# The third attention's routing of batch 0 one query tile later, and GpSimd's scatter pieces re-dealt, in a one-core FFN-attention-FFN kernel

## The chip, the cores and the metric

The kernel runs on one core of a Trainium2 chip. The metric is the device time of one execution in microseconds (us), lower is better. A "profiled execution" is one run recorded by the hardware profiler; its own time stands beside the medians of plain runs below.

## What is computed

The input x is 4 batches of 1024 rows of 128 float32 values. The kernel adds three sublayers to it:

```
x = x + 0.5 * ffn(layernorm(x))        # mixture of 8 experts, the top 2 of 8 by router logits
x = x + attn(layernorm(x))             # softmax(q1 k1) - lam * softmax(q2 k2), times v, then an RMS norm
x = x + 0.5 * ffn(layernorm(x))

logits = tgt @ Wr.T + br;  top_v, top_i = top_k(logits, 2);  top_w = softmax(top_v)
h = relu(tgt @ W1[e].T + b1[e]);  o = h @ W2[e].T + b2[e]   # for the two experts e of each row
ffn = layer_norm(tgt + sum over the two of top_w * o)
```

Rows are sent to their experts: in the second FFN each row is scattered, twice, to a place in an array sorted by expert in device memory, and the FFN reads that array in blocks of 128 rows.

## The kernel before, in words

Everything is written out by hand, engine by engine: each engine has its own program, in the order in which it runs, and semaphores join them. TensorE (PE) multiplies, ScalarE (ACT) does exponentials and copies, VectorE (DVE) reductions and adds, GpSimd (POOL) small column work and all indirect DMAs, SyncE (SP) the plain DMAs.

There are four attentions, one per batch; "the third attention" is that of batch 2, "the fourth" of batch 3. An attention has 8 query tiles of 128 rows (`for i in range(TB)`), numbered 0 to 7 here. For one tile:

- PE `scores` (L962 to L964, 12 matmuls: two score maps of 128x1024).
- DVE `maxima` (L1837, two reductions of a score map each), and then `difference` of the tile before (L1844, which subtracts the second softmax from the first).
- ACT `probabilities` (L788, two exponentials, each released by its maximum). The scores of the next tile wait for the first exponential, because they write the same banks.
- POOL `ratio` (L571, L572), which waits for both exponentials and which `difference` waits for.
- PE `turn` (L1152, transposes of the difference of tile i-2) and `values` (L1171, the product with v for tile i-3). The turns of tiles 5, 6 and 7 stand behind the tile loop.

The routing of the second FFN runs inside the attentions. The third attention routes batch 0 and the fourth batch 1, each in two DVE steps: `choose` (L1503 to L1514: the two best experts of each row, as one-hot maps and counts `cnt`) and `place` (L1522 to L1546: the slot of each row). Between them PE runs `prefix` (L1056, L1057, "the ranks' products", two matmuls on `cnt`) and ACT `gap` (L691, one exponential). `choose_tile(b)` and `place_tile(b)` give the query tile in which they stand: 3 and 5 in the third attention, 0 and 2 in the fourth. When `place` has written the slots (L1546), POOL may `scatter` (L499) the 16 pieces of that batch, one indirect DMA each. POOL's program deals the pieces out over the tiles, behind `ratio`.

Three other things share these tiles. At tile 3 of the third and fourth attention DVE adds the second half of the values of the batch before to x and takes the statistics of a layer norm (`add_values` L1825, L1334, L1340), and POOL then makes the reciprocal root (`rstd`, L479 to L482). ACT normalises rows of the batch before (`make_rows`, L649) in tiles 5 and 6 of the third attention. After the third attention's loop PE transposes the next batch (`turn_xn`, L1104), which waits for ACT's copy of the turn of tile 5 (L765), and that copy stands on ACT behind the first exponential of tile 7.

The second FFN starts when all 32 pieces of batches 0 and 1 have landed: SP waits for `rows_sent`, then loads the first blocks (L388), and PE transposes them (L1067) and multiplies (L1074, L1084).

Of the kernel before, what the change touches and what calls it, by code (L numbers as in the profile page):

```python
# [30 lines left out]
def macaron_kernel(nc, x_in, w_q12, w_k12, w_v, lq1, lk1, lq2, lk2, Wr, br, W1, b1, W2, b2, gamma, beta, out):  # L31
    BATCHES, S, D = x_in.shape
# [5 lines left out]
    PAIRS = 2 * TB  # L38
# [21 lines left out]
    with ctx:  # L60
# [9 lines left out]
        def bank(i, a=0, b=512):  # L70
            return banks[:, i * 512 + a:i * 512 + b]
# [157 lines left out]
        def routed(a):  # L229

            return a - BATCHES + GB
# [25 lines left out]
        def rows_of(b):  # L257

            return row_places[b % 2]
# [64 lines left out]

        def choose_tile(b):

            return 0 if b == BATCHES - 1 else 3

        def place_tile(b):

            return 2 if b == BATCHES - 1 else 5

        def wait_apart(eng, *waits):


            for sem, v in waits:
                eng.wait_ge(sem, v)
            eng.sem_inc(went_by, 1)
# [99 lines left out]
        def _(pool):  # L438
# [54 lines left out]
            def scatter(p, b, pieces=range(2 * TB)):  # L493

                if pieces[0] == 0:
                    wait_apart(pool, (slots_ready, GB + b + 1), (rows_copied, b + 1))
                for i in pieces:
                    j, k = i // 2, i % 2
                    pool.indirect_dma_start(rows[b // GB], bass.IndirectOffsetOnAxis(slot_v[:, b, j, k:k + 1], 0),  # L499
                                            rows_of(b)[:, j, k, :], None).then_inc(rows_sent[b % 2], 16)  # L500
# [66 lines left out]
            def ratio(b, i):  # L567

                c = slice(i, i + 1)
                wait_apart(pool, (p_ready, 2 * (TB * b + i) + 2))  # L570
                steps.then(pool.tensor_tensor(cc[:, c], l2[:, c], minus[:, :], ALU.pow))  # L571
                pool.tensor_scalar(cc[:, c], cc[:, c], l1[:, c], nlam[:, 0:1], ALU.mult, ALU.mult).then_inc(cc_ready, 1)  # L572

            n = BATCHES + 3
            for b in range(BATCHES):
                last, after = b > 0, b < BATCHES - 1
                for i in range(TB):
                    if last and i == 2:
                        value_scale(b - 1, 1)
                    ratio(b, i)  # L580
                    if i == TB - 1:
                        value_scale(b, 0)
                    if b == 0 and i == 1:
                        rstd(BATCHES + 2)
                    if after and i == (2 if b else 4):
                        rstd(n)
                        n += 1
                    if last and i == 3:
                        rstd(n)
                        n += 1  # L590
                    if b < 2 and i == 6:
                        rstd(n)
                        n += 1
                    if b == 0 and i < 5:
                        gather(2, ((4, 5, 6), (7, 8, 9), (10, 11), (12, 13), (14, 15))[i])
                    if b == 0 and i >= 6:
                        gather(3, range(2 * i - 12, 2 * i - 10))
                    if b == 1 and i < 5:
                        gather(3, (range(4, 7), range(7, 10), range(10, 12), range(12, 14), range(14, 16))[i])
                    if b == 2 and i >= 5:  # L600
                        scatter(1, 0, (range(3), range(3, 7), range(7, 10))[i - 5])
                    if b == 3 and i < 2:
                        scatter(1, 0, (range(10, 14), range(14, PAIRS))[i])
                    if b == 3 and 2 <= i < 6:
                        scatter(1, 1, (range(2), range(2, 5), range(5, 9), range(9, 13))[i - 2])
                    if b == 3 and i == TB - 1:
                        scatter(1, 1, range(13, PAIRS))
            assert n == 4 * BATCHES - 1, n
# [3 lines left out]
            for s in range(SLOTS):  # L612
# [3 lines left out]
                if ROWS_AT <= s < ROWS_AT + TB:  # L616
                    i = 2 * (s - ROWS_AT)
# [341 lines left out]
        def _(pe):  # L959
# [92 lines left out]
            def prefix(a):  # L1052

                pe.wait_ge(cnt_ready, routed(a) + 1)
                pe.wait_ge(lg_read, routed(a) + 1)
                pe.matmul(bank(7, 0, G), upper[:, :], cnt[:, :], start=True, stop=True)  # L1056
                pe.matmul(bank(7, G, 2 * G), ones[:, :], cnt[:, :], start=True, stop=True).then_inc(prefix_ps, 1)  # L1057
# [106 lines left out]
            def values(b, i):  # L1164

                t = TB * b + i
                pe.wait_ge(dT_sb, t + 1)
                if t:
                    pe.wait_ge(ss_ready, t)
                for k in range(TB):  # L1170
                    ins = pe.matmul(bank(6, 0, D), dT[t % 2][:, k * P:(k + 1) * P], vb[:, k * D:(k + 1) * D], start=(k == 0), stop=(k == TB - 1))  # L1171
                ins.then_inc(o_ps, 1)

            def attention(b):
                last, after = b > 0, b < BATCHES - 1
                a = BATCHES + b - 1
                for i in range(TB):
                    scores(b, i)
                    if b > 1 and i == 0:
                        logits(a - 1)  # L1180
                    if last and i == 0:
                        turn(b - 1, TB - 1)
                        values(b - 1, TB - 2)
                    if last and i == 1:
                        values(b - 1, TB - 1)
                    if i == 1:
                        multiply_Wv(b)
                    if b > 1 and i == choose_tile(b) + 1:
                        prefix(a - 1)
                    if 2 <= i < TB - 1:  # L1190
                        turn(b, i - 2)
                    if 3 <= i < TB - 1:
                        values(b, i - 3)
                    if last and not after and i == 5:
                        turn_rows(a, 0)
                    if last and not after and i == 6:
                        turn_rows(a, 1)
                turn(b, TB - 3)
                if not after:
                    logits(a)  # L1200
                values(b, TB - 4)
                if after:
                    turn_xn(b + 1)
                    values(b, TB - 3)
                    if last:
                        turn_rows(a, 0)
                    multiply_M(b + 1)
                    turn(b, TB - 2)
                    if last:
                        turn_rows(a, 1)  # L1210
                else:
                    turn(b, TB - 2)
                    values(b, TB - 3)
                    turn(b, TB - 1)
                    values(b, TB - 2)
                    prefix(a)
                    values(b, TB - 1)
# [45 lines left out]
            a = 2 * BATCHES - 1  # L1263
# [779 lines left out]
```

## Time and profile before

| | us |
|---|---|
| median of 3 runs (648.65 to 650.58) | 649.92 |
| the profiled execution | 649.61 |
| its span, first to last instruction | 647.9 |

| engine | busy us | share of the span |
|---|---|---|
| PE | 583.2 | 90% |
| DVE | 452.0 | 70% |
| ACT | 446.3 | 69% |
| POOL | 387.4 | 60% |

Of the chain of work that ended last, 55% of the span is PE's, 19% DVE's, 8% ACT's and 6% POOL's. A busy share is a mean over stages with different limits, so it is the order of events inside the third and the fourth attention that has to be read. Times in the text are us from the span's start; the third attention's scores begin at 327.3 and the second FFN's matmuls at 451.4.

### The profile page before, as it was taken

What the parts mean: (1) busy time and instruction counts of PE and PEld (TensorE: products, weight loads), DVE (VectorE), ACT (ScalarE), POOL (GpSimd) and SP (SyncE); (2) the same over time, 40 slices, a digit from 0 to 9 for tenths busy, and PEclk for the clock granted to TensorE, in tenths of its full rate; (3) what the DMA queues carried; (4) which work ended last, traced back from release to release, by engine and by line L of the source; (5) the groups of instructions that cost most, each with busy time, mean ns of one, the idle gap of its engine ahead of it and who ended that gap; (6) DMA issues with size and microseconds to landing.
All of it is one profiled execution on the core that took longest, in us unless ns stands there. A gap on an engine that the chain in (4) does not pass through costs nothing.

```text
span 647.9 us, 16591 instructions
## 1 busy us (share of the span) xinstructions
PE 583.2 (90%) x4362; PEld 536.0 (83%) x4362; DVE 452.0 (70%) x1421; ACT 446.3 (69%) x1224; POOL 387.4 (60%) x481
## 2 busy tenths in 40 slices
PE   5987999999999789898898899887999999899855
PEld 5877999999999678787797788787999999898821
DVE  4784788446684989699779968966647565477635
ACT  4755665766667577677887787675776777787724
POOL 3006565547677785678505486585775777756623
PEclk9588999999999999899999999998999999999958
DMA  8902233223324210000000001021441423630051
GB/s 254 326 12 57 77 77 72 79 69 88 84 68 82 53 30 14 18 24 22 5 2 0 6 30 34 18 69 31 95 103 58 102 79 80 216 95 26 24 194 66
DMA packets 41882, 45.97 MB, mean 71 GB/s; under 512 B 8726, under 2 KB 32706, under 8 KB 41536
## 3 DMA queue, kind: packets, MB, share of 16 engines
q1 hardware_dynamic: 32496, 27.13, 14.6%
q0 software_dynamic: 9088, 17.75, 10.3%
q8 instruction: 39, 0.64, 0.5%
q14 instruction: 51, 0.42, 0.2%
q10 hardware_dynamic: 208, 0.02, 0.0%
HBM read 25.95 MB, written 19.83 MB: 71 GB/s over the span
## 4 chain that ended last, share of the span: by engine, by line
PE 55%; DVE 19%; ACT 8%; issue 7%; POOL 6%; DMA 3%; ACTq 1%; SPq 0%; DVEq 0%; POOLq 0%
PE banks L1074 19%; PE banks L1084 19%; DVE nb L1837 6%; DVE scratch L1844 3%; PE banks L1067 2%; PE banks L1171 2%; PE banks L962 2%; PE banks L964 2%; PE banks L963 2%; POOL rows L499 1%; DVE st_r L1334 1%; POOL zb L512 1%; ACT tgt L649 1%; DVE st_x L1334 1%; DVE mv L1340 1%
## 5 line engine op out<-in xcount | busy, mean ns | idle before, releaser
L1074 PE MATMUL banks<-scratch 128*128 128x128 f32 x1248 | 169.1, 279 | 1.8 <-ACT scratch L706 1.6
L1084 PE MATMUL banks<-blocks,scratch 128*128 x1248 | 166.3, 276 | 2.6 <-ACT scratch L713 1.3
L1587 DVE TENSOR_SCALAR scratch<-banks,blocks 128x128 f32<-128x128 f32 x312 | 95.2, 346 | 91.6 <-PE banks L1074 80.8
L1074 PEld LDWEIGHTS banks<-scratch 128*128 128x128 f32 x1248 | 154.6, 195 | 4.4 <-issue 4.1
L1084 PEld LDWEIGHTS banks<-blocks,scratch 128*128 128x128 f32 x1248 | 151.8, 192 | 4.9 <-issue 4.6
L491 POOL DMA_INDIRECT scratch<-xrows,rowbuf x78 | 75.2, 965 | 82.0 <-DVE rowbuf L1482 41.4
L697 ACT ACTIVATE scratch<-banks 128x128 f32<-128x128 f32 x156 | 43.5, 279 | 88.8 <-PE banks L1067 87.9
L788 ACT ACTIVATE scratch<-banks,nb 128x1024 f32<-128x1024 f32 x64 | 71.3, 1115 | 47.7 <-DVE nb L1837 47.3
L524 POOL DMA_INDIRECT results<-scratch,places x78 | 78.4, 1005 | 34.7 <-issue 21.3
L713 ACT ACTIVATE scratch<-banks,blocks 128x128 f32<-128x128 f32 x312 | 96.8, 366 | 1.2 <-PE banks L1074 1.1
L706 ACT ACTIVATE scratch<-blocks 128x512 f32 x156 | 97.5, 625 | 0.1
L1837 DVE TENSOR_REDUCE nb<-banks 128x1 f32<-128x1024 f32 x64 | 76.3, 1215 | 10.4 <-PE banks L964 9.2
L499 POOL DMA_INDIRECT rows<-rowbuf,slot x64 | 67.8, 1059 | 26.2 <-issue 15.4
L962 PE MATMUL banks<-xnTh,xmh 128*128 128x512 f32 x128 | 53.4, 417 | 14.2 <-ACT scratch L788 13.7
L1171 PE MATMUL banks<-xn,scratch 128*128 128x128 f32 x512 | 64.7, 281 | 1.4 <-ACT scratch L774 1.3
L1171 PEld LDWEIGHTS banks<-xn,scratch 128*128 128x128 f32 x512 | 61.6, 196 | 2.7 <-issue 1.7
L1595 DVE TENSOR_TENSOR scratch<-banks,blocks 128x128 f32<-128x128 f32 x156 | 44.9, 288 | 26.6 <-PE banks L1084 19.1
L512 POOL DMA_INDIRECT zb<-yrows,slot x48 | 50.4, 1050 | 17.4 <-issue 12.5
L1067 PE MATMUL banks<-ident,scratch 128*128 128x128 f32 x156 | 43.7, 280 | 8.3 <-DMA scratch<-xrows,rowbuf 4.7
L964 PE MATMUL banks<-xnTh,xml 128*128 128x512 f32 x128 | 50.3, 393 | 0.0
L963 PE MATMUL banks<-xnTl,xmh 128*128 128x512 f32 x128 | 50.0, 391 | 0.0
L1844 DVE SCALAR_TENSOR_TENSOR scratch<-scratch,cc 128x1024 f32<-128x1024 f32 x32 | 41.0, 1280 | 5.7 <-POOL cc L572 5.7
(265 smaller groups left out, 896.5 us busy)
## 6 DMA issues: line engine op xcount, KB each, us to landing
scratch<-rows SPq DMA_DIRECT2D x78, 64.5 KB, 1.9
yrows<-scratch SPq DMA_DIRECT2D x78, 64.0 KB, 1.7
scratch<-in_L_ffn_W_dram SPq DMA_DIRECT2D x1, 2048.0 KB, 20.7
xrows<-tgt SPq DMA_DIRECT2D x4, 512.0 KB, 4.3
x<-in_L_attn_x_dram SPq DMA_DIRECT2D x3, 512.0 KB, 7.9
scratch<-xrows,rowbuf POOLq DMA_INDIRECT x78, 2.6
results<-scratch,places POOLq DMA_INDIRECT x78, 2.4
rows<-padrows SPq DMA_DIRECT2D x18, 64.5 KB
```

The lines of the kernel that those rows point to most:

```text
L491: pool.indirect_dma_start(xt_v[:, r, 0:D], None, xrows, bass.IndirectOffsetOnAxis(idx[:, T:T + 1], 0)).then_inc(came_or_sent[r], 16)
L499: pool.indirect_dma_start(rows[b // GB], bass.IndirectOffsetOnAxis(slot_v[:, b, j, k:k + 1], 0), rows_of(b)[:, j, k, :], None).then_inc(ro ...
L524: pool.indirect_dma_start(results, bass.IndirectOffsetOnAxis(places[:, q:q + 1], 0), ys[:, r * D:(r + 1) * D], None, bounds_check=2 * N - ...
L706: act.activation(staged(T, 0, FC), blocks[:, bass.ds(at, F)], ACT.Copy).then_inc(w1_sb, 1)
L713: ins = act.activation(hT_of(T, c), hT_at(T, c), ACT.Relu, bias=blocks[:, B1_AT + c:][:, bass.ds(at, 1)], scale=1.0)
L788: act.activation(pp, banks[:, 2 * m * 512:(2 * m + 2) * 512], ACT.Exp, bias=nb[:, 2 * i + m:2 * i + m + 1], scale=1.0, accum_out=ll[:, i:i ...
L962: pe.matmul(o, ah, bh, start=True, stop=False)
L1074: ins = pe.matmul(hT_at(T, c), staged(T, c), xT_of(T), start=True, stop=True)
L1084: ins = pe.matmul(y_at(T), hT_of(T, c), blocks[:, W2_AT + c * D:][:, bass.ds(at, D)], start=(c == 0), stop=(c == FC - 1))
L1171: ins = pe.matmul(bank(6, 0, D), dT[t % 2][:, k * P:(k + 1) * P], vb[:, k * D:(k + 1) * D], start=(k == 0), stop=(k == TB - 1))
L1587: ins = dve.tensor_scalar(hT_of(T, c), hT_at(T, c), blocks[:, B1_AT + c:][:, bass.ds(at, 1)], 0.0, ALU.add, ALU.max)
L1837: dve.tensor_reduce(nb[:, c], banks[:, 2 * m * 512:(2 * m + 2) * 512], AX_X, ALU.max, negate=True).then_inc(nb_ready, 1)
```

## The change

It moves `choose` and `place` of the third attention one query tile later on DVE and `gap` on ACT with them, moves `prefix` behind the turn and the values of its tile on PE, and deals POOL's 32 scatter pieces of batches 0 and 1 anew: batch 0's start one tile later, in tile 6 of the third attention, and end one tile later, in tile 2 of the fourth; batch 1's start in tile 3 of the fourth. No instruction is added or removed.

```diff
         def choose_tile(b):
-            return 0 if b == BATCHES - 1 else 3
+            return 0 if b == BATCHES - 1 else 4
         def place_tile(b):
-            return 2 if b == BATCHES - 1 else 5
+            return 2 if b == BATCHES - 1 else 6
...
-                    if b == 2 and i >= 5:
-                        scatter(1, 0, (range(3), range(3, 7), range(7, 10))[i - 5])
-                    if b == 3 and i < 2:
-                        scatter(1, 0, (range(10, 14), range(14, PAIRS))[i])
-                    if b == 3 and 2 <= i < 6:
-                        scatter(1, 1, (range(2), range(2, 5), range(5, 9), range(9, 13))[i - 2])
+                    if b == 2 and i >= 6:
+                        scatter(1, 0, (range(2), range(2, 6))[i - 6])
+                    if b == 3 and i < 3:
+                        scatter(1, 0, (range(6, 10), range(10, 14), range(14, PAIRS))[i])
+                    if b == 3 and 3 <= i < 6:
+                        scatter(1, 1, (range(4), range(4, 8), range(8, 13))[i - 3])
                     if b == 3 and i == TB - 1:
                         scatter(1, 1, range(13, PAIRS))
...
                     if i == 1:
                         multiply_Wv(b)
-                    if b > 1 and i == choose_tile(b) + 1:
-                        prefix(a - 1)
                     if 2 <= i < TB - 1:
                         turn(b, i - 2)
                     if 3 <= i < TB - 1:
                         values(b, i - 3)
+                    if b > 1 and i == choose_tile(b) + 1:
+                        prefix(a - 1)
```

Pieces of batch 0 and batch 1 by tile, before and now:

```
third attention    tile 5: 3 -> 0   tile 6: 4 -> 2   tile 7: 3 -> 4
fourth attention   tile 0: 4 -> 4   tile 1: 2 -> 4   tile 2: 2 -> 2   tile 3: 3 -> 4   tile 4: 4 -> 4   tile 5: 4 -> 5   tile 7: 3 -> 3
```

On DVE, this is the piece of the difference behind the maxima and the difference of tile 3 of the third attention (L1825, L1334 and L1340 are the values of batch 1 and their statistics, L1503 is the first instruction of `choose`):

```order
 L1837 TENSOR_REDUCE nb<-banks 128x1 x2
 L1844 SCALAR_TENSOR_TENSOR scratch<-scratch,cc 128x1024
+L1825 SCALAR_TENSOR_TENSOR x<-scratch,so,x 128x128 x4
+L1334 BN_STATS st_r<-x 128x6 x4
+L1340 BN_AGGR mv<-st_r 128x2 x8
+L1837 TENSOR_REDUCE nb<-banks 128x1 x2
+L1844 SCALAR_TENSOR_TENSOR scratch<-scratch,cc 128x1024
 L1503 TENSOR_REDUCE m<-lg 128x8
 L1504 TENSOR_TENSOR eq<-lg,m 128x8x8
```

The statistics and the maxima of tile 4 now stand ahead of `choose`, which had stood ahead of both.

On POOL, this is the fourth attention from the last row of `rstd` in tile 3 to the ratio of tile 6, of before:

```order
L482 TENSOR_SCALAR nm<-nm 128x8
L499 DMA rows<-rowbuf,slot 17536x129 x3
L571 TENSOR_TENSOR cc<-l,minus 128x1
L572 TENSOR_SCALAR cc<-cc,l,nlam 128x1
L499 DMA rows<-rowbuf,slot 17536x129 x4
L571 TENSOR_TENSOR cc<-l,minus 128x1
L572 TENSOR_SCALAR cc<-cc,l,nlam 128x1
L499 DMA rows<-rowbuf,slot 17536x129 x4
L571 TENSOR_TENSOR cc<-l,minus 128x1
L572 TENSOR_SCALAR cc<-cc,l,nlam 128x1
```

and the same stretch of the change:

```order
L482 TENSOR_SCALAR nm<-nm 128x8
L499 DMA rows<-rowbuf,slot 17536x129 x4
L571 TENSOR_TENSOR cc<-l,minus 128x1
L572 TENSOR_SCALAR cc<-cc,l,nlam 128x1
L499 DMA rows<-rowbuf,slot 17536x129 x4
L571 TENSOR_TENSOR cc<-l,minus 128x1
L572 TENSOR_SCALAR cc<-cc,l,nlam 128x1
L499 DMA rows<-rowbuf,slot 17536x129 x5
L571 TENSOR_TENSOR cc<-l,minus 128x1
L572 TENSOR_SCALAR cc<-cc,l,nlam 128x1
```

Two more scatter pieces, 13 for 11, stand between `rstd` and the ratio of tile 6.

## Rows read from the trace of the kernel before

**Rows 1.** Timeline of DVE, third attention: start us, us, engine, line, work, count, [idle before]

```profile
348.49 2.32 DVE L1837 TENSOR_REDUCE nb<-banks 128x1 f32<-128x1024 f32 x2
350.73 1.27 DVE L1844 SCALAR_TENSOR_TENSOR scratch<-scratch,cc 128x1024 f32<-128x1024 f32 x1
351.92 0.27 DVE L1503 TENSOR_REDUCE m<-lg 128x8 f32<-128x64 f32 x1
...
355.43 1.13 DVE L1825 SCALAR_TENSOR_TENSOR x<-scratch,so,x 128x128 f32<-128x128 f32 x4
...
358.17 2.32 DVE L1837 TENSOR_REDUCE nb<-banks 128x1 f32<-128x1024 f32 x2
...
366.06 0.18 DVE L1522 COPY rowbuf<-dest 128x16 int32<-128x16 int32 x1
...
369.26 2.35 DVE L1837 TENSOR_REDUCE nb<-banks 128x1 f32<-128x1024 f32 x2
...
373.46 2.60 DVE L1837 TENSOR_REDUCE nb<-banks 128x1 f32<-128x1024 f32 x2 [0.66 <-PE banks L964]
```

**Rows 2.** Timeline of PE, third attention: first scores of tiles 4 to 7, `prefix`, `turn_xn`

```profile
350.97 0.50 PE L962 MATMUL banks<-xnTh,xmh 128*128 128x512 f32 x1
...
355.49 0.43 PE L1056 MATMUL banks<-cnt,upper 128*128 128x64 f32 x2 [1.49 <-DVE cnt L1513]
...
360.66 0.50 PE L962 MATMUL banks<-xnTh,xmh 128*128 128x512 f32 x1 [1.84 <-ACT scratch L788]
...
366.10 0.48 PE L962 MATMUL banks<-xnTh,xmh 128*128 128x512 f32 x1
...
371.77 0.50 PE L962 MATMUL banks<-xnTh,xmh 128*128 128x512 f32 x1
...
377.86 1.06 PE L1104 MATMUL banks<-ident,xn 128*128 128x128 f32 x8 [0.40 <-ACT scratch L765]
```

**Rows 3.** Timeline of ACT, third attention: exponential of tile 4, rows, exponential of tile 7

```profile
359.40 1.11 ACT L788 ACTIVATE scratch<-banks,nb 128x1024 f32<-128x1024 f32 x1 [4.49 <-DVE nb L1837]
...
374.06 1.65 ACT L649 ACTIVATE rowbuf<-x,nm,rs 128x128 f32<-128x128 f32 x4
375.60 1.12 ACT L788 ACTIVATE scratch<-banks,nb 128x1024 f32<-128x1024 f32 x1
```

**Rows 4.** Timeline of POOL, fourth attention, tiles 2 to 6

```profile
405.30 0.54 POOL L571 TENSOR_TENSOR cc<-l,minus 128x1 f32<-128x1 f32 x1 [1.20 <-ACT scratch L788]
...
409.11 1.08 POOL L499 DMA_INDIRECT rows<-rowbuf,slot  x1 [2.82 <-DVE slot L1546]
...
414.69 0.27 POOL L479 TENSOR_SCALAR rs<-mv 128x8 f32<-128x8 f32 x1 [1.68 <-DVE mv L1340]
...
419.90 0.96 POOL L499 DMA_INDIRECT rows<-rowbuf,slot  x1 [0.31 <-issue]
...
430.35 2.10 POOL L499 DMA_INDIRECT rows<-rowbuf,slot  x1 [0.16 <-ACT scratch L788]
...
436.25 0.58 POOL L571 TENSOR_TENSOR cc<-l,minus 128x1 f32<-128x1 f32 x1
```

**Rows 5.** Timeline of DVE, fourth attention: the differences of tiles 5 and 6

```profile
430.22 1.29 DVE L1844 SCALAR_TENSOR_TENSOR scratch<-scratch,cc 128x1024 f32<-128x1024 f32 x1 [1.16 <-POOL cc L572]
...
437.31 1.28 DVE L1844 SCALAR_TENSOR_TENSOR scratch<-scratch,cc 128x1024 f32<-128x1024 f32 x1 [2.37 <-POOL cc L572]
```

**Rows 6.** Timeline of PE, end of the fourth attention: the turn of tile 6

```profile
438.65 1.09 PE L1152 MATMUL banks<-ident,scratch 128*128 128x128 f32 x8 [0.52 <-DVE scratch L1844]
```

**Rows 7.** Chain that ended last: start us, us, what; into the second FFN

```profile
444.48 2.34 DMA rows<-rowbuf,slot
...
450.98 0.48 PE banks L1067
```

**Rows 8.** Windows: stretch and us, busy us (count) by engine, granted clock, DMA share, GB/s

```profile
444.00:446.50 2.50, 0.27 (x3) 0.08 (x1) 2.23 (x11) 1.78 (x5) 1.13 (x2) 1.00 0.17 55
...
450.00:452.00 2.00, 1.17 (x4) 0.77 (x4) 0.01 (x1) 1.60 (x9) 1.34 (x4) 0.50 0.28 66
```

## The prediction

> **What bounds the kernel now.** I read the chain of work that ended last first, and in it only the two attentions that the diff touches; then the timelines of DVE, PE, ACT and POOL through them.
>
> In the third attention the work of DVE bounds. A tile costs PE 5.44 us where nothing is waited for (360.66 to 366.10, [rows 2]). From tile 4 to tile 5 it takes 9.69 (350.97 to 360.66). The reason stands on DVE [rows 1]: behind the maxima and the difference of tile 3 come `choose` (351.92 to 355.43, 3.51 us) and the values with their statistics (355.43 to 358.17, 2.74 us), and only then the maxima of tile 4. ACT has waited 4.49 us for them [rows 3], and PE waits twice: 1.49 us at the ranks' products and 1.84 us for the exponential [rows 2]. From the start of a tile's maxima to the exponential it is 1.23 us (358.17 to 359.40), to the next tile's scores 2.49 (358.17 to 360.66).
>
> In the fourth attention another engine takes over: POOL. From `rstd` of tile 3 (414.69) to the ratio of tile 6 (436.25) it runs without a pause longer than an issue, with 11 scatter pieces in between [rows 4]. A piece takes 0.96 us and 0.31 of issue, 1.27 us. DVE waits for the ratio of tile 6, 2.37 us [rows 5], and TensorE's turn of that tile waits for DVE [rows 6]. From there the chain goes over the last three pieces, the landing of the last (issued 444.48, 2.34 us), and the load of the first block to 450.98, where the second FFN's matmuls come [rows 7]. So a microsecond saved in the third attention counts only as far as POOL passes it on in the fourth.
>
> **The change, part by part.** I replay the tiles with the links just read.
>
> *Tile 4, the third attention.* The statistics come straight behind the difference of tile 2, so the maxima of tile 4 start at 351.92 + 2.74 = 354.66. PE has the scores long since (350.97 + 1.69, the time from a tile's first scores to its maxima, 371.77 to 373.46). The scores of tile 5 follow at 354.66 + 2.49 = 357.15, before 360.66: 3.51 us won, the whole of `choose`.
>
> *Tile 5.* `choose` comes after these maxima and a difference. That pair took 3.43 us (348.49 to 351.92), so it runs from 358.09 to 361.60, and the maxima of tile 5 start there. The scores of tile 6 follow at 364.09, before 366.10: 2.01 left.
>
> *The ranks' products.* They now stand behind the turn and the values. The counts are ready at 361.6, and PE, which began tile 5 at 357.15 and has 5.44 us of work, reaches the products at 362.6 and waits no more. They cost a few tenths of matmul time, hidden behind PE's wait for the exponential until 364.09. The 1.49 us that vanish here are inside the 3.51, not beside it.
>
> *Tile 6.* The maxima start at 364.09 + 1.69 = 365.78 and, since they wait for PE, take 2.60 (the length at 373.46); the difference takes 1.19 (350.73 to 351.92). Then comes `place`, 369.57 to 372.77 (3.20 us, 366.06 to 369.26). The scores of tile 7 come at 364.09 + 5.44 = 369.53 (before 371.77), but their maxima wait for `place`: 372.77, before 373.46. Of 2.24 us 0.69 is left.
>
> *Out of the third attention.* In the kernel before, the exponential of tile 7 could have begun at 373.46 + 1.23 = 374.69, but ACT was in its rows until 375.60 [rows 3]. Those rows now start earlier, by about the two microseconds of tile 6, and are done by 373.5. The exponential runs at 372.77 + 1.23 = 374.00, which is 1.60 us earlier. PE's `turn_xn` hangs on ACT's copy right behind that exponential, so it moves from 377.86 to 376.26. **The third attention gives 1.60 us.** `gap` is one short activation, put behind work of ACT that is not waited for; it costs nothing as long as ACT waits for maxima, and 0.2 us if it doesn't.
>
> *POOL in tiles 1 and 2 of the fourth attention.* Two pieces more in tile 1, 2 x 1.27 = 2.54 us. They hide: POOL had 1.20 us of idle time before the ratio of tile 2 and 2.82 before the first piece of batch 1 [rows 4], and the latter wait falls away, because tile 2's pieces are still batch 0's. The ratio of tile 2 may come late by 2.54 - 1.20 = 1.3 us against its exponential, but its difference stands behind `place` and the maxima of tile 3 on DVE. Without that cover it would cost the 1.3.
>
> *POOL from tile 3 on.* `rstd` waits for DVE's statistics, so it starts 1.60 us earlier, at 413.09. Then come 13 pieces instead of 11 up to the ratio of tile 6: 2 x 1.27 = 2.54 us more with no pause to hide in. The ratio of tile 6 comes at 436.25 - 1.60 + 2.54 = 437.19, which is 0.94 us later. What is late next is the difference and the turn of tile 6, then, in the same order as before, the last ratio, the last three pieces, their landing and the load. The second FFN starts 0.94 us later. Nothing in it was moved, so I carry this shift to the end.
>
> **Sum:** 649.61 (the profiled execution) - 1.60 + 2.54 = 650.55. That execution lies 0.31 below the median of three, so the median would be between 650.5 and 650.9; I say 650.6.
>
> **A cost that the rows leave open.** A piece that starts while DVE runs a difference is longer: the one at 430.35, 0.13 us behind the start of DVE's L1844 [rows 5], took 2.10 instead of 0.96 [rows 4]. An added piece so costs 1.27 or about 2.4. I take 1.27 for both, because the pieces that follow a ratio meet a difference in either deal, and the added ones stand at the end of their tiles. The sum's bounds are 0.94 and 0.94 + 2 x 1.14 = 3.2 on this account, and from below -1.60, if two pieces hide after all.
>
> The Trainium skill ("SBUF — State Buffer", section "Who interferes with whom") says that a VectorE instruction with two SBUF inputs and a GpSimd instruction that reads SBUF contend for one shared port pair, and that the second to issue blocks fully until the first is done. L1844 has two such inputs; the 2.10 us piece agrees. By that rule every further meeting would cost the rest of a difference, and it speaks against packing more pieces between the differences; it gives the collision rival below.
>
> **The rivals.**
>
> *The two pieces hide.* Then the 1.60 us stay: 648.0. For it: POOL's wait for `slot` falls away, and the tail after it could have slack that I don't see. Against it: DVE's 2.37 us wait for the ratio of tile 6 says that POOL is behind, not ahead.
>
> *The whole `choose` is won.* If the stall does not come back in tiles 5 and 6, 3.51 us pass through, and the pieces hide too: 646.1. Against it: DVE's work in the third attention stays the same, and the maxima of tiles 5 and 7 now stand directly behind `choose` and `place`.
>
> *The third attention gives nothing: slower.* `place` now stands between the scores and the maxima of the last tile, with no later tile of that loop to make it good. The gain is 375.60 - (scores of tile 6 + 1.69 + 2.60 + 1.19 + 3.20 + 1.23), so it falls one for one with the scores of tile 6. If these come at 366.10 as before, it is -0.41, and the sum 649.61 + 0.41 + 2.54 = 652.6. It decides from 365.1 on, where the gain is below 0.59 and the loss above 0.3%. Against it: two links of 2.49 would have to be 0.5 us too short each.
>
> *Collisions.* One added piece inside a difference gives 650.55 + 1.14 = 651.7, two give 652.8.
>
> *TensorE's clock.* PE waited 0.52 us before the turn of tile 6 [rows 6]; now its earlier work ends 1.60 us sooner and the turn comes 0.94 later, so it waits some 3.1. In the kernel before, after the stretch from 444.0 to 446.5 with 0.27 us of matmuls, the granted clock stood at 0.50 (1.2 GHz) in 450 to 452 [rows 8]. If the clock falls at the turn, the work from 438.65 to 444.27 takes twice its 5.6 us; 2.23 us of idle time behind it absorb part, and 3.4 us are lost: 654.0. Against it: a wait of 1.84 in tile 5 left the matmuls behind it at their length, and the fall need not come before the work is done.
>
> **How the numbers follow.** Forecast 0.66; pieces hidden 0.10; all of `choose` won 0.04; nothing won 0.09; collisions 0.07; clock 0.04. A measurement of this kernel can tell about 0.3%, 1.95 us, from no change: below 647.97 is faster, above 651.87 slower. Faster: the whole `choose`, and the low edge of "hidden" (0.03), 0.07. Slower: nothing won, half of the collisions, the clock, and the forecast's upper edge (0.03), 0.19 or 0.20. Same 0.73. The likeliest case by itself lies between 649.8 and 651.6; for 8 in 10 the range takes in the hidden pieces below and one collision or a lost gain above, 648.2 to 652.7.
>
> **What would show it.** Right: no wait of PE at the ranks' products in the third attention; the scores of tile 5 near 357.2 and of tile 6 near 364.1; `place` ending near 372.8 with the maxima of tile 7 right behind; `turn_xn` near 376.3; POOL without pause from 413.1 to the ratio of tile 6 near 437.2; DVE's wait for it near 4.9 (2.37 + 1.60 + 0.94); the first block's transpose near 451.9. Wrong: a pause of POOL between tiles 3 and 6, a `turn_xn` not earlier than 377, pieces of 2 us in new places, or a granted clock of 0.5 before the turn of tile 7.

## The result and the profile after

| | before | after |
|---|---|---|
| median, us (22 runs each, lowest to highest) | 648.91 (647.57 to 653.27) | 651.55 (648.74 to 653.67) |
| ratio to before, 95% interval | | 1.0037 (1.0024 to 1.0051) |
| the profiled execution, its span | 649.61, 647.9 | 650.96, 649.2 |

The change makes the kernel slower by 0.37%, 2.4 us (the two medians differ by 2.6). The prediction was 650.6 with a range of 648.2 to 652.7, so the time lies in the range; but the step from before to after, which I put at 0.94, is 2.4, just outside the bound of 0.3%. That the time itself is met within 1 us is in part luck: the sum was set beside a median of three runs, 649.92, and 22 runs of the same kernel give 648.91, so a level that was 1.0 too high made up for part of a step that was too small.

Two executions don't start the third attention at the same time. I use the second turn of rows just ahead of it (L1041) as the zero of each kernel: 326.96 before, 327.83 after, 0.87 later from stages that the change does not touch. "Relative" below means from there.

Timeline of DVE after, third attention: the maxima of tiles 4 to 7, the first instruction of `choose`, the last of `place`, and later the difference of tile 6 of the fourth attention:

```profile
355.55 2.32 DVE L1837 TENSOR_REDUCE nb<-banks 128x1 f32<-128x1024 f32 x2
...
358.98 0.27 DVE L1503 TENSOR_REDUCE m<-lg 128x8 f32<-128x64 f32 x1
...
362.51 2.35 DVE L1837 TENSOR_REDUCE nb<-banks 128x1 f32<-128x1024 f32 x2
...
366.71 1.23 DVE L1837 TENSOR_REDUCE nb<-banks 128x1 f32<-128x1024 f32 x1 [0.66 <-PE banks L964]
...
373.54 0.17 DVE L1546 CAST slot<-slotf 128x16 int32<-128x16 f32 x1
373.62 2.35 DVE L1837 TENSOR_REDUCE nb<-banks 128x1 f32<-128x1024 f32 x2
...
439.64 1.28 DVE L1844 SCALAR_TENSOR_TENSOR scratch<-scratch,cc 128x1024 f32<-128x1024 f32 x1 [4.80 <-POOL cc L572]
```

Timeline of PE after: the zero, the first scores of tiles 5, 6 and 7, the products, `turn_xn`, and the end of the fourth attention:

```profile
327.83 0.60 PE L1041 MATMUL banks<-ident,rowbuf 128*128 128x128 f32 x4
...
358.03 0.50 PE L962 MATMUL banks<-xnTh,xmh 128*128 128x512 f32 x1 [0.49 <-ACT scratch L788]
...
363.55 0.33 PE L1056 MATMUL banks<-cnt,upper 128*128 128x64 f32 x2
...
365.02 0.50 PE L962 MATMUL banks<-xnTh,xmh 128*128 128x512 f32 x1 [0.91 <-ACT scratch L788]
...
370.48 0.47 PE L962 MATMUL banks<-xnTh,xmh 128*128 128x512 f32 x1
...
377.14 1.06 PE L1104 MATMUL banks<-ident,xn 128*128 128x128 f32 x8 [0.99 <-ACT scratch L765]
...
440.98 1.10 PE L1152 MATMUL banks<-ident,scratch 128*128 128x128 f32 x8 [3.68 <-DVE scratch L1844]
441.91 3.28 PE L1171 MATMUL banks<-xn,scratch 128*128 128x128 f32 x16
```

Less the offset of 0.87, the scores of tiles 5, 6 and 7 stand at 357.16, 364.15 and 369.61; the replay had 357.15, 364.09 and 369.53. The wait of 1.49 at the products [rows 2] is gone. The maxima of tile 7 follow `place` at once, at 372.75 (replay 372.77), and `turn_xn` comes at 376.27 (376.26). The third attention gives what the prediction said.

Timeline of POOL after, fourth attention, from `rstd` to the ratio of tile 6:

```profile
413.92 0.27 POOL L479 TENSOR_SCALAR rs<-mv 128x8 f32<-128x8 f32 x1 [1.54 <-DVE mv L1340]
...
418.11 1.10 POOL L499 DMA_INDIRECT rows<-rowbuf,slot  x1 [0.57 <-issue]
419.51 1.04 POOL L499 DMA_INDIRECT rows<-rowbuf,slot  x1 [0.30 <-issue]
...
424.32 2.08 POOL L499 DMA_INDIRECT rows<-rowbuf,slot  x1 [0.17 <-issue]
...
431.42 2.09 POOL L499 DMA_INDIRECT rows<-rowbuf,slot  x1 [0.16 <-issue]
...
438.59 0.57 POOL L571 TENSOR_TENSOR cc<-l,minus 128x1 f32<-128x1 f32 x1
```

From `rstd` to this ratio it is 24.67 us (413.92 to 438.59), before 21.56 (414.69 to 436.25, [rows 4]): 3.11 more, where the prediction had 2.54. DVE's wait for the ratio is 4.80 (predicted 4.9). That the two agree is luck: relative, the ratio comes 1.47 later and not 0.94, and DVE is ready for it 0.97 earlier (434.84 after, 434.94 before) and not 1.60.

The two added pieces of tile 1 hide, as assumed: the ratio of tile 2, behind them, starts at 406.12, relative 405.25, where it started at 405.30 [rows 4].

Chain that ended last, after: the last piece's landing and the second transpose of the second FFN, behind which its first matmuls stand (454.19):

```profile
446.81 2.83 DMA rows<-rowbuf,slot
...
453.74 0.33 PE banks L1067
```

The landing of the last piece took 2.83, before 2.34 [rows 7]. Windows around the second FFN's start, after (stretch, us, busy us of PE, PEld, DVE, ACT and POOL, granted clock, DMA share, GB/s):

```profile
442.00:444.00 2.00, 2.00 (x13) 2.00 (x12) 0.52 (x2) 1.02 (x1) 1.74 (x3) 0.57 0.00 0
444.00:446.00 2.00, 2.00 (x13) 2.00 (x13) 1.86 (x8) 0.54 (x3) 1.61 (x2) 0.58 0.11 37
...
452.00:456.00 4.00, 2.34 (x15) 1.83 (x16) 1.47 (x6) 3.24 (x14) 2.69 (x5) 1.00 0.21 53
```

and of before:

```profile
448.00:452.00 4.00, 3.17 (x14) 2.41 (x13) 1.77 (x8) 1.82 (x9) 1.34 (x4) 0.52 0.20 50
452.00:456.00 4.00, 4.00 (x25) 4.00 (x25) 1.22 (x5) 2.51 (x8) 3.19 (x4) 0.63 0.32 83
```

TensorE's granted clock is near 0.5 (1.2 GHz) for some microseconds in both kernels, but in different work: after, in the attention's tail, behind the wait of 3.68 us before the turn of tile 6; before, in the second FFN's first blocks.

### The profile page after: what moved, and what is told of

The parts are those of the page before. It is cut to its first block, busy times and chain, and to the rows that moved or that the text cites. A ratio compares the mean times of both kernels' runs of the same rounds, so it can differ in the third digit from the quotient of the medians.

```text
span 649.2 us, 16591 instructions
## 1 busy us (share of the span) xinstructions
PE 582.0 (90%) x4362; PEld 535.6 (82%) x4362; DVE 451.5 (70%) x1421; ACT 446.6 (69%) x1224; POOL 385.8 (59%) x481
## 4 chain that ended last, share of the span: by engine, by line
PE 55%; DVE 18%; POOL 8%; ACT 8%; issue 7%; DMA 3%; ACTq 0%; SPq 0%; DVEq 0%; POOLq 0%
PE banks L1074 19%; PE banks L1084 19%; DVE nb L1837 5%; DVE scratch L1844 3%; PE banks L1067 2%; POOL rows L499 2%; PE banks L1171 2%; PE banks L962 2%; PE banks L964 2%; PE banks L963 2%; DVE st_r L1334 1%; POOL zb L512 1%; ACT tgt L649 1%; PE banks L990 1%; POOL rs L480 1%
## 5 line engine op out<-in xcount | busy, mean ns | idle before, releaser
L1074 PE MATMUL banks<-scratch 128*128 128x128 f32 x1248 | 167.8, 278 | 2.3 <-ACT scratch L706 1.6
L1074 PEld LDWEIGHTS banks<-scratch 128*128 128x128 f32 x1248 | 153.2, 193 | 5.2 <-issue 4.8
L499 POOL DMA_INDIRECT rows<-rowbuf,slot x64 | 65.8, 1029 | 24.1 <-issue 16.6
L1067 PE MATMUL banks<-ident,scratch 128*128 128x128 f32 x156 | 43.4, 278 | 9.0 <-DMA scratch<-xrows,rowbuf 4.5
L571 POOL TENSOR_TENSOR cc<-l,minus 128x1 f32<-128x1 f32 x32 | 19.8, 618 | 48.4 <-ACT scratch L788 48.1
```

The source lines that it names most:

```text
L1074: ins = pe.matmul(hT_at(T, c), staged(T, c), xT_of(T), start=True, stop=True)
```

## The experiments

All numbers of the table are relative, in us, as differences to the profiled execution of before (last piece issued 117.52, first matmuls of the second FFN, L1074, 124.48, end of the span 320.94). The last two columns are the granted clock in two windows of that execution. Ratios compare all runs of a kernel with runs of before on the same chip.

| kernel | ratio (95%) | last piece | second FFN | end | 452:456 | 560:570 |
|---|---|---|---|---|---|---|
| before | | 0 | 0 | 0 | 0.63 | 1.00 |
| after | 1.0037 (1.0024 to 1.0051) | +1.46 | +1.88 | +0.43 | 1.00 | 1.00 |
| e1_deal_alone | 1.0044 (1.0028 to 1.0060) | +3.06 | +2.95 | +3.55 | 1.00 | 0.83 |
| e2_move_old_tail | 1.0008 (0.9995 to 1.0021) | -1.63 | -0.40 | -0.41 | 0.65 | 1.00 |
| e3_products_ahead | 1.0061 (1.0044 to 1.0079) | +2.07 | +1.94 | +2.82 | 1.00 | 0.87 |
| e4_two_to_tile7 | 1.0064 (1.0045 to 1.0083) | +1.48 | +1.52 | +3.81 | 0.52 | 0.83 |
| f1_before_filled | 0.9999 (0.9985 to 1.0013) | +0.02 | -0.04 | -0.61 | 0.57 | 1.00 |
| f2_after_filled | 1.0062 (1.0040 to 1.0084) | +1.53 | +2.25 | +3.37 | 1.00 | 0.83 |
| f3_e2_filled | 0.9968 (0.9952 to 0.9983) | -1.56 | -1.67 | -3.00 | 1.00 | 1.00 |
| f4_before_weigh_later | 0.9981 (0.9965 to 0.9996) | +0.04 | -0.08 | -0.59 | 0.53 | 1.00 |
| g1_filled_and_weigh | 0.9950 (0.9933 to 0.9967) | -1.55 | -1.65 | -4.24 | 1.00 | 1.00 |
| g2_after_weigh_later | 0.9998 (0.9983 to 1.0013) | +1.46 | +1.35 | -0.91 | 1.00 | 1.00 |

### The two halves of the change apart

**e1** is the kernel before with the new deal of the pieces alone (the `-` and `+` lines on `scatter` of the change's diff).

> The kernel before with GpSimd's new deal of the pieces only; choose, place and the products stay where they were. Theory (the pieces between rstd and the ratio of tile 6 decide): the third attention gives nothing, the two pieces cost 2.54 us and the wait of batch 1's first piece some 0.4 in the same stretch, so the second FFN starts 2.9 us later than before and the time is about 1.0045 of before, 1.6 us worse than with the move. Rival (the move in the third attention is what costs, the deal is hidden): within 0.1% of before.

Measured 1.0044. The last piece comes 3.06 us later than before and 1.60 later than in the changed kernel (+3.06 against +1.46): the move's gain, 1.60 as predicted, arrives at the last piece in full, and the deal costs 3.06. In the time that gain is not seen: e1's ratio is only 0.0007 above the changed kernel's, 0.5 us where 1.6 was expected, with an uncertainty of about 0.002.

**e2** is the other half: the change's moves, and a deal that leaves batch 1's pieces where they were and puts the displaced pieces of batch 0 into tile 7 of the third attention (5 pieces, before 3) and tile 1 of the fourth (4, before 2).

```diff
-                    if b == 2 and i >= 5:
-                        scatter(1, 0, (range(3), range(3, 7), range(7, 10))[i - 5])
+                    if b == 2 and i >= 6:
+                        scatter(1, 0, (range(3), range(3, 8))[i - 6])
                     if b == 3 and i < 2:
-                        scatter(1, 0, (range(10, 14), range(14, PAIRS))[i])
+                        scatter(1, 0, (range(8, 12), range(12, PAIRS))[i])
```

> The changed kernel with the fourth attention's pieces from tile 2 on dealt as before (11 between rstd and the ratio of tile 6); the pieces of batch 0 that this leaves over go into tiles 6 and 7 of the third attention (3 and 5) and tiles 0 and 1 of the fourth (4 and 4). Theory: the 1.60 us of the third attention stay, the second FFN starts 1.6 us earlier than before, time about 0.9975 of before. Rival (the gain is lost elsewhere, in the last tiles of the third attention or by TensorE's clock): 1.000 or more.

Missed: 1.0008, not faster. The last piece is 1.63 us earlier, as expected, but the second FFN starts only 0.40 earlier. Timeline of PE of this kernel, the products and the values of tile 7:

```profile
444.82 0.69 PE L1056 MATMUL banks<-cnt,upper 128*128 128x64 f32 x2 [2.27 <-DVE cnt L1513]
...
445.73 3.73 PE L1171 MATMUL banks<-xn,scratch 128*128 128x128 f32 x16
```

The wait of 2.27 us before the products is as long as before; now the low clock comes right at its end, so the values of tile 7 take 3.73 (they took 2.72 before, at 447.03) and PE reaches the second FFN too late to use the earlier rows. The gain reached the last piece and was lost between it and the first matmul.

**e3** is the changed kernel with the ranks' products back ahead of the turn and the values.

```diff
+                    if b > 1 and i == choose_tile(b) + 1:
+                        prefix(a - 1)
                     if 2 <= i < TB - 1:
                         turn(b, i - 2)
                     if 3 <= i < TB - 1:
                         values(b, i - 3)
-                    if b > 1 and i == choose_tile(b) + 1:
-                        prefix(a - 1)
```

> The changed kernel with the ranks' products put back ahead of the turn and the values. Theory: TensorE waits for the counts of choose in tile 5 (from the end of its scores, 2.86 us after their start, to the end of choose), then still has the turn and the values to do, so the scores of tile 6 come about 0.5 us later and turn_xn and the end with them: 0.1% slower than the changed kernel. Rival (the products' place is worth the 1.49 us wait seen before): 1.5 us slower than the changed kernel.

Timeline of PE, third attention:

```profile
360.10 0.43 PE L1056 MATMUL banks<-cnt,upper 128*128 128x64 f32 x2 [1.50 <-DVE cnt L1513]
```

The wait is back, and the last piece is 0.61 later than in the changed kernel (+2.07 against +1.46). So the move of the products is worth 0.6 of the 1.60 us. The ratio is 0.24% above that of the changed kernel, more than the 0.1% expected, but the two intervals overlap.

**e4** is the changed kernel with two pieces of tile 5 of the fourth attention moved to tile 7, which empties the stretch before the ratio of tile 6.

```diff
-                        scatter(1, 1, (range(4), range(4, 8), range(8, 13))[i - 3])
+                        scatter(1, 1, (range(4), range(4, 8), range(8, 11))[i - 3])
                     if b == 3 and i == TB - 1:
-                        scatter(1, 1, range(13, PAIRS))
+                        scatter(1, 1, range(11, PAIRS))
```

> The changed kernel with two pieces of batch 1 moved from tile 5 of the fourth attention behind the last ratio (3 and 5 instead of 5 and 3). Theory (the landing of the last piece starts the second FFN): the ratio and the turn of tile 6 come 2.5 us earlier, TensorE's wait before that turn falls from 3.7 to about 1.1 us, and the second FFN starts at the same time as in the changed kernel; time as the changed kernel's, about 1.003 of before. Rival (the turn of tile 6, or TensorE's clock after its wait, decides): 1.5 us or more faster than the changed kernel, within 0.1% of before.

Timeline of PE, the turn of tile 6 and the first transpose of the second FFN:

```profile
438.00 1.09 PE L1152 MATMUL banks<-ident,scratch 128*128 128x128 f32 x8 [1.16 <-DVE scratch L1844]
...
451.62 0.30 PE L1067 MATMUL banks<-ident,scratch 128*128 128x128 f32 x1 [3.24 <-issue]
```

PE's wait at the turn falls from 3.68 to 1.16, and the last piece comes at +1.48, as without the edit. So it is the last piece that sets the second FFN's start, and the late ratio of tile 6 only sets how PE waits on the way. The kernel is no faster: its ratio is 1.0064, where 1.003 was expected, and the end of its profile lies 3.4 us behind that of the changed kernel (+3.81 against +0.43), which nothing in the attention explains. The windows of its second FFN do:

```profile
452.00:456.00 4.00, 3.11 (x13) 2.87 (x14) 0.45 (x2) 2.71 (x11) 3.05 (x4) 0.52 0.43 101
...
560.00:570.00 10.00, 8.61 (x62) 8.48 (x63) 2.70 (x9) 9.09 (x34) 7.68 (x8) 0.83 0.62 206
```

The clock fell twice, in the first blocks behind the wait of 3.24, and again near 562. The windows of e1 show the second fall too:

```profile
560.00:570.00 10.00, 8.00 (x56) 7.87 (x57) 2.61 (x10) 8.38 (x31) 7.57 (x9) 0.83 0.65 218
```

### TensorE kept busy in the tail

The next three fill PE's waits at the end of the fourth attention with dummy transposes into a bank of scores that nobody reads any more; their work is extra.

```diff
+            def stay_warm(b, n):
+                pe.wait_ge(p_ready, 2 * (TB * b + TB - 1) + 1)
+                warm(n)
...
                     values(b, TB - 2)
+                    stay_warm(b, 18)
                     prefix(a)
```

**f1** is the kernel before with these 18. **f2** is the changed kernel with 28, placed ahead of the turn of tile 6. **f3** is e2 with the 18.

> The kernel before with 18 dummy transposes (of the identity, into a score bank that is done with) on TensorE between the values of tile 6 and the ranks' products of the fourth attention, where it waits 2.26 us. Theory (TensorE's clock falls after that wait and the second FFN begins at 1.2 GHz): the granted clock stays at 1.00 from 448 to 455, the first three blocks take 3.3 us instead of 4.6, time about 0.998 of before. Rival (the clock there is hidden by the DMA of the first blocks): 1.000.

> The changed kernel with 28 dummy transposes on TensorE ahead of the turn of tile 6, where it now waits 3.7 us. Theory (the last scatter piece sets the start of the second FFN): the clock does not fall at 442 to 446, the turn, the values and the products come earlier, and the second FFN starts at the same time, 1.9 us later than before; time as the changed kernel's, 1.0025 to 1.004 of before. Rival (the longer wait and TensorE's clock are the loss): 1.001 or less.

> The run with the move and the old tail of pieces (e2), with the 18 dummy transposes between the values of tile 6 and the products of the fourth attention. Theory (there the 1.6 us reached the last piece but TensorE's values of tile 7 at 1.2 GHz, 3.73 us, held the second FFN's start): the values take 2 us, the first block's matmuls start 1.6 us earlier than before and run at full clock, time about 0.9955 of before. Rival (the 1.6 us are lost in the second FFN whatever the clock at its start): 1.000.

f1 missed. Windows of f1:

```profile
448.00:452.00 4.00, 2.31 (x18) 1.79 (x17) 2.26 (x11) 1.60 (x8) 1.50 (x4) 1.00 0.14 37
452.00:456.00 4.00, 4.00 (x22) 4.00 (x23) 0.80 (x3) 2.84 (x10) 3.12 (x4) 0.57 0.34 95
```

The clock stayed at 1.00 through the tail, and fell 4 us later instead, behind the waits for the first rows: the first blocks ran at 0.57, and the ratio is 0.9999.

f2 asks whether the low clock behind the turn of tile 6 is what the change lost. Timeline of PE:

```profile
440.11 1.09 PE L1152 MATMUL banks<-ident,scratch 128*128 128x128 f32 x8 [0.64 <-DVE scratch L1850]
...
448.88 3.25 PE L1171 MATMUL banks<-xn,scratch 128*128 128x128 f32 x16
...
453.62 1.13 PE L1074 MATMUL banks<-scratch 128*128 128x128 f32 x8 [0.31 <-ACT scratch L706]
```

The wait at the turn is 0.64, yet the second FFN starts at +2.25, no earlier. The clock fell behind the next wait (2.28 us, at the products), and the values of tile 7 took 3.25: the low stretch was moved and not removed, so f2 alone doesn't answer. e4 does: it waits 1.16 at that turn and keeps its clock there, and its second FFN starts at +1.52. So the low clock at the turn of tile 6 is not the loss at this start. The ratio of f2, 1.0062, is above both forecasts (1.0025 to 1.004, and 1.001); its interval and the changed kernel's overlap.

f3 does what e2 should have done. Timeline of PE:

```profile
444.30 2.00 PE L1171 MATMUL banks<-xn,scratch 128*128 128x128 f32 x16
...
448.57 1.13 PE L1074 MATMUL banks<-scratch 128*128 128x128 f32 x8
```

The values of tile 7 take 2.00, the second FFN starts 1.67 us earlier than before, and the ratio is 0.9968 (expected 0.9955, inside the interval): faster than both kernels. The move and the fill are each worth nothing alone (1.0008 and 0.9999) and 0.3% together.

### The wait in the second FFN

Every kernel so far has a wait of PE of 1.4 to 2.25 us near 558, behind ACT, which itself waits for a transfer. Timelines of before, ACT and PE:

```profile
556.99 0.69 ACT L863 ACTIVATE sum_r<-zb,wts 128x128 f32<-128x128 f32 x2 [3.41 <-DMA zb<-results]
```

```profile
557.99 0.30 PE L1067 MATMUL banks<-ident,scratch 128*128 128x128 f32 x1 [2.16 <-ACT scratch L697]
```

In the profiles of e1, e3, e4 and f2 the clock fell behind it. f4, g1 and g2 let the last sublayer's merging of batches 0 and 1 run one block of rows later: ACT's weighing of the expert outputs, and the DVE and POOL steps behind it. f4 does it in the kernel before, g2 in the changed one; g1 is f3 with the same edit.

```diff
-        LAST_AT, LAST_BY = GSLOTS + 9, 9
+        LAST_AT, LAST_BY = GSLOTS + 10, 9
```

> The kernel before with the last sublayer's merging of batches 0 and 1 (LAST_AT) one block later in the second FFN. Theory (ScalarE waits there for its load, TensorE waits 2.2 us for ScalarE near 558, and its clock falls behind that wait in some executions and not in others, which widens the spread of every kernel here): TensorE's wait falls below 0.7 us, the spread of the runs narrows, time about 0.997 of before. Rival (the wait is hidden): 1.000, with the same spread.

> The kernel with the change's moves, the deal that puts one piece more into tiles 6 and 7 of the third attention, 18 dummy transposes between the values of tile 6 and the ranks' products, and ACT's weighing of the last experts one group later. Theory (two gains that don't touch each other: the second FFN's start about 1.7 us earlier, ratio 0.997, and the wait of TensorE near 558 gone, ratio 0.998): 0.995 of the kernel before, about 645.7 us. Rival (both gains are one and the same, the clock kept up in the second FFN, and the second adds nothing): 0.997, 647.1 us. In the profile the theory wants the second FFN's first matmuls 1.5 to 1.8 us earlier than before, measured from the second turn of rows, and no wait over 1 us of TensorE near 556; both theories want a granted clock of 1.00 in 444 to 456.

> The changed kernel with ACT's weighing of the last experts one group later, so that TensorE's wait of about 2 us near 558 goes. Theory (the change's loss is the later start of the second FFN, 1.9 us, and the clock after the wait near 558 adds some tenths in some executions): ratio 1.0015 to 1.0025 to the kernel before, that is the change's 1.0037 less what the same edit gave the kernel before, 0.0019; the start of the second FFN stays 1.9 us late. Rival (the change's loss sits mostly in clock falls behind the wait near 558): 1.000 or less, and executions as close together as those of the kernel before.

f4 gave 0.9981, near the 0.997 expected; its runs, 646.30 to 649.73, lie no closer together. g1 gave 0.9950, the theory's 0.995: the two gains add up (the rival's 0.997 lies at the edge of the interval). Timeline of PE of g1, the second FFN's start and the place where the wait was:

```profile
450.33 1.13 PE L1074 MATMUL banks<-scratch 128*128 128x128 f32 x8
...
556.26 1.13 PE L1074 MATMUL banks<-scratch 128*128 128x128 f32 x8 [0.31 <-ACT scratch L706]
```

No wait is left near 556. The seven runs of g1 lie between 645.38 and 646.65, where the 18 of before beside it lie between 647.51 and 650.71. At 645.98 it is the fastest version of this study.

g2 went the rival's way by its ratio, 0.9998, and its runs (647.09 to 650.21) lie as far apart as those of before. On the changed kernel the edit is worth 0.4%, on the kernel before 0.2%; that difference is no larger than its uncertainty, about 0.25%. Timeline of PE of g2:

```profile
438.52 1.09 PE L1152 MATMUL banks<-ident,scratch 128*128 128x128 f32 x8 [3.68 <-DVE scratch L1844]
...
451.20 1.13 PE L1074 MATMUL banks<-scratch 128*128 128x128 f32 x8
```

The attention is that of the changed kernel, with the same wait of 3.68 and a second FFN that starts late (+1.35), so the theory's part on the attention stands.

It does not follow that falls of the clock were the change's loss. The second FFN has 78 transposes (L1067); the 45th stands before the wait near 558 and the 63rd well behind it. These are the two in before, in e1 and in g2:

```profile
540.50 0.27 PE L1067 MATMUL banks<-ident,scratch 128*128 128x128 f32 x1
...
577.52 0.27 PE L1067 MATMUL banks<-ident,scratch 128*128 128x128 f32 x1
```

```profile
544.27 0.27 PE L1067 MATMUL banks<-ident,scratch 128*128 128x128 f32 x1
...
582.80 0.27 PE L1067 MATMUL banks<-ident,scratch 128*128 128x128 f32 x1
```

```profile
539.79 0.27 PE L1067 MATMUL banks<-ident,scratch 128*128 128x128 f32 x1
...
574.73 0.27 PE L1067 MATMUL banks<-ident,scratch 128*128 128x128 f32 x1
```

Relative, and as differences to before:

| kernel | 45th | 63rd | end |
|---|---|---|---|
| after | +0.92 | +0.83 | +0.43 |
| e1 | +2.42 | +3.93 | +3.55 |
| e2 | -0.23 | -0.42 | -0.41 |
| e3 | +1.51 | +3.27 | +2.82 |
| e4 | +2.75 | +4.18 | +3.81 |
| f1 | +0.01 | -0.30 | -0.61 |
| f2 | +2.69 | +3.61 | +3.37 |
| f3 | -2.58 | -2.71 | -3.00 |
| f4 | +0.03 | -2.15 | -0.59 |
| g1 | -2.64 | -4.77 | -4.24 |
| g2 | +0.88 | -1.20 | -0.91 |

Between the two transposes e1, e3, e4 and f2, in which the clock fell, lose 0.9 to 1.8 us; after, e2, f1 and f3 gain 0.1 to 0.3. The later merging wins 2.1 to 2.2 us there (f4, g1, g2) against before, whose clock had not fallen there either: that is the wait itself. A part of it is paid back behind the 63rd transpose, where these three lose 0.3 to 1.6 us and the others don't. So g2's ratio doesn't tell how much of the change's loss was clock.

## Why the prediction was right, and where it was wrong

**The third attention gives 1.60 us: right.** Each of the replayed times was met within 0.1 us, and the last piece of e1 and of the changed kernel differ by 1.60. The rivals "the whole choose is won" and "nothing won" fall: `place` does stand between the last scores and their maxima, and the scores of tile 6 came at 364.15, well before the 365.1 from which that would have cost.

**The two pieces don't hide: right, but "2 x 1.27 = 2.54" is too small.** The stretch grew by 3.11. Of the 0.57 over, 0.40 is the first piece of batch 1: it stands behind two waits of its batch that the later ones don't have (0.57 us of issue in place of 0.17). Before, that piece stood in tile 2, in a pause of 2.82 [rows 4]; the deal moved it to the front of the saturated stretch. I counted the pieces and not that one of them is another kind. The other 0.17 lies in the lengths of two pieces (1.04 for the second, where a plain one takes 0.96; 2.08 in tile 4, where before had 1.86). e1 and the changed kernel agree on the whole: 3.06, against 2.54 predicted.

**Collisions: none added, as assumed.** Two pieces of this stretch are long, at 424.32 and 431.42, each 0.13 us behind the start of a difference; before there were two as well (1.86 at 424.75; 2.10 at 430.35, [rows 4]). Timeline of DVE after, the difference that the first of them meets:

```profile
424.19 1.29 DVE L1844 SCALAR_TENSOR_TENSOR scratch<-scratch,cc 128x1024 f32<-128x1024 f32 x1 [0.57 <-POOL cc L572]
```

Timelines of before, DVE and POOL, a piece that meets one and is not longer, and the piece of 1.86:

```profile
410.43 1.32 DVE L1844 SCALAR_TENSOR_TENSOR scratch<-scratch,cc 128x1024 f32<-128x1024 f32 x1
```

```profile
410.49 0.95 POOL L499 DMA_INDIRECT rows<-rowbuf,slot  x1 [0.30 <-issue]
...
424.75 1.86 POOL L499 DMA_INDIRECT rows<-rowbuf,slot  x1 [0.30 <-issue]
```

The piece of 2.08 is 1.12 over a plain one, and of the difference (424.19 to 425.48) 1.16 were left. The Trainium skill ("SBUF — State Buffer", section "Who interferes with whom") says that the second to issue waits until the first is done. This length agrees. One piece of before, issued 0.06 us behind the start of a difference (410.49 against 410.43), took 0.95, which the rule does not explain.

**"The second FFN starts 0.94 us later": mis-sized.** By the rows it is -1.64 (`rstd` earlier, relative) + 3.11 + 0.49 (the landing) - 0.08 (the rest) = 1.88. The landing is this execution's own: in g2, with the same deal, the way from the last piece's issue to the first matmul is 6.85 us (444.35 to 451.20), after 7.38, before 6.96. So where the last piece goes out 1.46 to 1.48 late the second FFN starts 1.35 to 1.52 late (g2, e4), and 1.88 in the execution shown. The term that was too small is the deal's: 3.11 in place of 2.54. The transpose that I looked for near 451.9 comes at 452.87, relative; it is that of the second block and not, as I read [rows 7], of the first, but the first matmuls stand behind it in both kernels.

**"Nothing in it was moved, so I carry this shift to the end": this step failed.** The shift does not stay what it is at the second FFN's start. In the profiled execution of after it goes from +1.88 to +0.92 at the 45th transpose, +0.83 behind the wait near 558 and +0.43 at the end. The first part goes with the clock of the first blocks, 1.00 where before has 0.63, but not by it alone: e1 and e3, with 1.00 too, give back 0.53 and 0.43, and f2 loses 0.44. In e1, e3, e4 and f2 a fall behind the wait adds 0.9 to 1.8.

The profiled pair alone would make the change 0.43 slower; the ratio says 2.4. The pair is not a typical one: the profiled execution of before lies 0.70 above the median of its 22 runs, that of after 0.59 below. The remaining 2 us are not in this pair of profiles. A fall behind the wait near 558 is a candidate for most of them, since it came in four of the five profiles that start the second FFN late, but it is argued and not shown: the mean clock of an execution does not tell (0.962 in the profiles of after, e3 and f2, of which two have the fall). Without the wait the changed kernel is at 0.9998. Between g2 and f4, both without it, 0.0017 is left, 1.1 us with an uncertainty of about 1.4; that agrees with the shift of the second FFN's start, and also with the 0.43. That the deal is what costs is shown by the kernels as wholes: alone it gives 1.0044 (e1), and without it the same moves give 1.0008 (e2).

**TensorE's clock as a rival: it happened and did not cost what I priced.** The wait at the turn of tile 6 was 3.68 (I had 3.1), and the values behind it took 3.28 where they took 1.95: the clock had fallen, which I had listed as a sign of being wrong. The waits behind absorbed it: e4 takes the wait away and starts the second FFN no earlier than 1.5 late. Where the clock did cost time in these profiles is the second FFN.

**What stays open.** It is not settled how the 2.4 us divide between the later start of the second FFN and the clock in it. All kernels without the later merging wait 1.4 to 2.25 us near 558, but the clock fell behind it in four of the five profiles whose second FFN starts late and in none of the four that start on time or early (before, e2, f1, f3). Why it falls in some is not settled either; nine profiles are few, and I did not test what in the stage before it decides.

## What to carry to other kernels

When a deal of transfers is moved, price each by its own row: the first of a batch carries the waits of its batch, and it matters where that one lands. A shift at the start of a stage need not reach the stage's end: here the second FFN changed it by -1.45 us (after) to +2.29 (e4), and in both the granted clock differed from that of before. Look for waits of about 2 us in the stage, and compare the same instruction at several places in it, not only the ends. A gain in front of a wait of TensorE may need the wait filled before it shows: here the move and the fill did nothing alone and 0.3% together.

## What was not expected of the hardware

The stretch of low clock moved with the fill: alone (f1) the fill did not take it away, and with the move (f3) it did. In windows of 4 us from 436 to 460, those below 0.7 lay at 448 to 456 before (0.52, 0.63), at 444 to 456 in e2 (0.57, 0.50, 0.65), at 452 to 456 in f1 (0.57), and nowhere in f3. In the second FFN the same program with a wait of 1.4 to 2.25 us kept its clock in some executions and lost it in others, at a cost of 0.9 to 1.8 us. With both places filled or emptied (g1) the runs spread over 1.3 us where those of before spread over 3.2, but seven runs are few, and the two places are not the only source of spread: the zero itself, ahead of everything that was edited, lies between 325.34 (e3) and 328.31 (e1) in the twelve profiles. In the three earliest (e3, g2, f3) the granted clock at 32 to 36 us was 1.00, in the other nine 0.50. The profiled runs of e3 and f3 are the fastest of their kernels, that of e1 the slowest, so the total of a single profiled execution says little about a change here.
